# The sampling of the four-group deformable layer as one unrolled sequence of 64 tiles, three patch slots and four hat slots

**Trace summary.** One profiled execution on the slowest core, in us unless ns is written; L12 is line 12 of the kernel. 1 busy time (PEld: TensorE's weight loads), 2 busy tenths in 40 slices (PEclk: granted clock), 3 DMA queues, 4 the chain that ended last, 5 costly groups with the idle time before them and its releaser, 6 DMA issues. The chain is left out here.

```text
span 4751.9 us, 94471 instructions
## 1 busy us (share of the span) xinstructions
PE 3758.3 (79%) x27577; PEld 3096.0 (65%) x27577; DVE 2590.7 (55%) x6540; ACT 1738.1 (37%) x4716; POOL 2042.5 (43%) x2520
## 2 busy tenths in 40 slices
PE   6999898999899765888836887777773788777777
PEld 3857564676756455878824776777772477777777
DVE  4535323344522214656614668777772466877777
ACT  3434321343322112444423444444442344444444
POOL 1312100221200112323214777777771477777776
PEclk9999756999965877989968898989886889988998
DMA  2000102000000422434467887999996788799997
GB/s 84 0 1 0 36 0 71 1 0 1 0 1 5 134 80 90 131 118 125 132 190 224 298 295 274 331 333 333 330 327 189 233 291 301 284 341 336 341 342 289
DMA packets 331554, 818.51 MB, mean 172 GB/s; under 512 B 37655, under 2 KB 134199, under 8 KB 330831
## 3 DMA queue, kind: packets, MB, share of 16 engines
q0 software_dynamic: 168192, 612.44, 35.9%
q1 hardware_dynamic: 154211, 194.94, 13.4%
q10 hardware_dynamic: 8940, 8.53, 0.6%
HBM read 735.98 MB, written 79.81 MB: 172 GB/s over the span
## 5 line engine op out<-in xcount | busy, mean ns | idle before, releaser
L1098 POOL DMA_INDIRECT v2a_arena<-table_v,v2a_idx_now x576 | 722.1, 1254 | 227.2 <-issue 118.3
L1098 POOL DMA_INDIRECT v2b_arena<-table_v,v2b_idx_now x576 | 716.2, 1243 | 219.0 <-issue 118.6
L1297 DVE SCALAR_TENSOR_TENSOR v2b_val<-v2b_arena,v2b_wt_now,v2b_val 128x256 f32<-128x256 f32 x1728 | 698.5, 479 | 175.9 <-ACT v2b_val L1170 169.1
L1297 DVE SCALAR_TENSOR_TENSOR v2a_val<-v2a_arena,v2a_wt_now,v2a_val 128x256 f32<-128x256 f32 x1728 | 698.7, 479 | 174.5 <-ACT v2a_val L1170 171.8
L1253 PE MATMUL v2b_banks<-v2b_val_t,v2b_w_tap 128*128 128x128 f32 x4608 | 629.4, 290 | 7.5 <-ACT v2b_val_t L1179 7.4
L1253 PE MATMUL v2a_banks<-v2a_val_t,v2a_w_tap 128*128 128x128 f32 x4608 | 630.6, 290 | 4.5 <-ACT v2a_val_t L1179 4.5
L1253 PEld LDWEIGHTS v2a_banks<-v2a_val_t,v2a_w_tap 128*128 128x128 f32 x4608 | 595.9, 207 | 8.5 <-ACT v2a_val_t L1179 6.4
L1253 PEld LDWEIGHTS v2b_banks<-v2b_val_t,v2b_w_tap 128*128 128x128 f32 x4608 | 593.2, 206 | 12.3 <-ACT v2b_val_t L1179 10.0
L1865 DVE TENSOR_REDUCE att_neg_max<-att_banks 128x1 f32<-128x308 f32 (+2 forms) x428 | 226.9, 530 | 520.5 <-PE att_banks L1747 503.1
L1592 POOL COPY att_v_now<-att_area 96x308 f32 (+2 forms) x164 | 77.1, 470 | 999.4 <-PE att_banks L1747 715.7
L1666 ACT ACTIVATE att_prob<-att_banks,att_neg_max 128x240 f32<-128x240 f32 (+2 forms) x556 | 270.1, 489 | 447.3 <-DVE att_neg_max L1865 447.2
(11 more groups left out here) (252 smaller groups left out, 5632.9 us busy)
## 6 DMA issues: line engine op xcount, KB each, us to landing
v_got<-values_v SPq DMA_DIRECT2D x512, 100.0 KB
att_area<-in_x SPq DMA_DIRECT2D x32, 512.0 KB, 4.8
v2a_xc<-x SPq DMA_DIRECT2D x32, 512.0 KB, 5.6
table_v<-v2a_tok SPq DMA_DIRECT2D x64, 256.0 KB, 4.0
v2b_xc<-x SPq DMA_DIRECT2D x32, 512.0 KB, 5.9
table_v<-v2b_tok SPq DMA_DIRECT2D x64, 256.0 KB, 4.0
v2a_arena<-table_v,v2a_idx_now POOLq DMA_INDIRECT x576, 6.0
v2b_arena<-table_v,v2b_idx_now POOLq DMA_INDIRECT x576, 6.2
```

Source lines behind the costliest of these rows:

```text
L1098: nc.gpsimd.indirect_dma_start(got[:, s, t], None, elements, bass.IndirectOffsetOnAxis(idx_now[:, q, t:t + 1], 0)).then_inc(gathered[s][t ...
L1297: nc.vector.scalar_tensor_tensor(val[:, s, t], got[:, s, t, C * j:C * j + C], wt_now[:, q, t, j:j + 1], val[:, s, t], ALU.mult, ALU.add).t ...
```

**Starting point.**

| | before |
|---|---|
| median of three runs | 4752.94 us |
| lowest, highest | 4751.21, 4762.57 us |
| profiled execution, own time | 4753.54 us |
| its span in the profile | 4751.9 us |
| TensorE matmul busy | 3758.3 us (79%) |
| VectorE busy | 2590.7 us (55%) |
| ScalarE busy | 1738.1 us (37%) |
| GpSimd busy | 2042.5 us (43%) |
| first `turn` matmul, last `blend` matmul start | 1832.5, 2385.5 us |
| mean granted TensorE clock of the run | 0.851 |

**Reference program.**

```python
# xp: the normalized image as (n, L, c); G = 4 groups, K = 9 taps
value = (xp @ w_value + b_value).reshape(n, h, w, G, CG)
om = (xp @ w_om + b_om).reshape(n, L, G, 3 * K).transpose(0, 2, 1, 3)
off, mask = om[..., :2 * K].reshape(n, G, L, K, 2), om[..., 2 * K:]
py, px = base_y + off[..., 1], base_x + off[..., 0]
sampled = _dcnv4_sample(value, py, px, mask, h, w)      # bilinear, zero outside, summed over the taps
out = sampled.transpose(0, 2, 1, 3).reshape(n, L, c) @ w_out + b_out
out = batch_norm(out)                                   # fixed mean and variance
x = x + out * jax.nn.sigmoid(out)
```

**Change tried.** The loop over the images is gone from all five engines: one Python loop unrolls all 64 tiles, and addresses are fixed numbers instead of offsets by the loop's register. The patches get a third slot; the hats get a fourth, and their preparation runs three tiles ahead instead of two and goes on across the border between the images. The pipeline of results also goes on across it.

```diff
-    HATS = 3
+    HATS = 4
+    WINDOWS = 3
...
-        self.window = lay(2, SUBS, C)
+        self.window = lay(self.WINDOWS, SUBS, C)
...
-    def bodies(self, eng):
-
-        with eng.Fori(0, B) as b:
-            yield b, NTILE * b
-
-    def slot_uses(self, b, v):
-
-        return NCHUNK // 2 * b + v // 2
+    def slot_uses(self, n):
+
+        return n // TPC // 2
...
-        for b, n0 in self.bodies(sp):
-            for t in range(NTILE):
-                v, q, u = t // TPC, t % TPC, t % 2
-                sp.wait_ge(s["used"], 2 * (n0 + t) + 2)
-                row, col = QR * v + SUB * (q // 2), SUB * SUBS * (q % 2)
-                for sx in range(SUBS):
-                    src = values[bass.ds(b, 1), row:row + WR, col + SUB * sx:col + SUB * sx + WC, :]
-                    sp.dma_start(self.window[0:self.CELLS, u, sx], src.rearrange("a y x c -> (a y) x c")).then_inc(self.window_loaded[u], 16)
-                if q == 1:
-                    sp.wait_ge(self.out_stored[v % 2], 16 * self.slot_uses(b, v) + 16)
-                    sp.dma_start(self.m["xc"][:, v % 2], image_chunk(x_in, b, v)).then_inc(self.res_loaded[v % 2], 16)
-                if q == TPC - 1 and v > 0:
-                    self.store(sp, x_out, b, v - 1)
-            self.store(sp, x_out, b, NCHUNK - 1)
+        for n in range(B * NTILE):
+            b, t = divmod(n, NTILE)
+            v, q, u = t // TPC, t % TPC, n % self.WINDOWS
+            if n >= self.WINDOWS:
+                sp.wait_ge(s["used"], 2 * (n - self.WINDOWS) + 6)
+            row, col = QR * v + SUB * (q // 2), SUB * SUBS * (q % 2)
+            for sx in range(SUBS):
+                src = values[b, row:row + WR, col + SUB * sx:col + SUB * sx + WC, :]
+                sp.dma_start(self.window[0:self.CELLS, u, sx], src)\
+                    .then_inc(self.window_loaded[u], 16)
+            if q == 1:
+                sp.wait_ge(self.out_stored[v % 2], 16 * self.slot_uses(n) + 16)
+                sp.dma_start(self.m["xc"][:, v % 2], image_chunk(x_in, b, v)).then_inc(self.res_loaded[v % 2], 16)
+            if q == TPC - 1 and n >= TPC:
+                self.store(sp, x_out, n // TPC - 1)
+        self.store(sp, x_out, B * NCHUNK - 1)
...
-        def distances(n0, t):
-
-            n, u = n0 + t, t % self.HATS
-            pool.wait_ge(s["outers"], 4 * n + (8 if t < 2 else 4))
+            return self.m["om"][:, n, :].rearrange("p (g o) -> p g o", g=4)
+
+        def distances(n):
+
+            u = n % self.HATS
+            pool.wait_ge(s["outers"], 4 * n + 4)
...
-        for b, n0 in self.bodies(pool):
-            distances(n0, 0)
-            distances(n0, 1)
-            for t in range(NTILE):
-                masks(n0 + t, t % self.HATS)
-                if t + 2 < NTILE:
-                    distances(n0, t + 2)
+        for n in range(self.HATS - 1):
+            distances(n)
+        for n in range(B * NTILE):
+            masks(n, n % self.HATS)
+            if n + self.HATS - 1 < B * NTILE:
+                distances(n + self.HATS - 1)
...
-        dve.sem_inc(s["outers"], 12)
+        dve.sem_inc(s["outers"], 16)
...
-        for b, n0 in self.bodies(dve):
-            for t in range(NTILE):
-                n, u = n0 + t, t % self.HATS
-                dve.wait_ge(s["hats"], n + 1)
-                for g in range(4):
-                    if g % 2 == 0:
-                        dve.wait_ge(s["turned"], 2 * n + g // 2 + 1)
-                    for ky in range(3):
-                        taps = slice(K2 * g + 3 * ky, K2 * g + 3 * ky + 3)
-                        dst = self.outer[:, (4 * t + g) % self.OUTERS, self.SPAN * ky:self.SPAN * ky + self.PITCH]
-                        dst = dst.rearrange("p (t w) -> p t w", t=3)[:, :, 0:WC * TR].rearrange("p t (r c) -> p t r c", c=WC)
-                        ins = nc.vector.tensor_tensor(
-                            dst[:, :, :, 0:TC], self.hat_y[u][:, taps].unsqueeze(3).to_broadcast([P, 3, TR, TC]),
-                            self.hat_x[u][:, taps].unsqueeze(2).to_broadcast([P, 3, TR, TC]), ALU.mult)
-                    ins.then_inc(s["outers"], 1)
-                    if g == 1 and t >= 3:
-                        self.result(dve, stats, b, n0, t - 3)
-            for t in range(NTILE - 3, NTILE):
-                self.result(dve, stats, b, n0, t)
-
-    def result(self, dve, stats, b, n0, t):
+        for n in range(B * NTILE):
+            u = n % self.HATS
+            dve.wait_ge(s["hats"], n + 1)
+            for g in range(4):
+                if g % 2 == 0:
+                    dve.wait_ge(s["turned"], 2 * n + g // 2 + 1)
+                for ky in range(3):
+                    taps = slice(K2 * g + 3 * ky, K2 * g + 3 * ky + 3)
+                    dst = self.outer[:, (4 * n + g) % self.OUTERS, self.SPAN * ky:self.SPAN * ky + self.PITCH]
+                    dst = dst.rearrange("p (t w) -> p t w", t=3)[:, :, 0:WC * TR].rearrange("p t (r c) -> p t r c", c=WC)
+                    ins = nc.vector.tensor_tensor(
+                        dst[:, :, :, 0:TC], self.hat_y[u][:, taps].unsqueeze(3).to_broadcast([P, 3, TR, TC]),
+                        self.hat_x[u][:, taps].unsqueeze(2).to_broadcast([P, 3, TR, TC]), ALU.mult)
+                ins.then_inc(s["outers"], 1)
+                if g == 1 and n >= 3:
+                    self.result(dve, stats, n - 3)
+        for n in range(B * NTILE - 3, B * NTILE):
+            self.result(dve, stats, n)
...
-            pe.wait_ge(s["outers"], 4 * n + 2 * pair + 14)
...
+            pe.wait_ge(s["outers"], 4 * n + 2 * pair + 18)
...
-                pe.wait_ge(self.window_loaded[u], 16 * SUBS * (NTILE // 2 * b + t // 2 + 1))
+                pe.wait_ge(self.window_loaded[w], 16 * SUBS * (n // self.WINDOWS + 1))
...
-        for b, n0 in self.bodies(pe):
-            for t in range(NTILE + 1):
-                if t < NTILE:
-                    turn(n0, t, 0)
-                if t > 0:
-                    apply(b, n0, t - 1, 1)
-                if t < NTILE:
-                    turn(n0, t, 1)
-                    apply(b, n0, t, 0)
-                if t > 0:
-                    blend(n0, t - 1)
+        for n in range(B * NTILE + 1):
+            if n < B * NTILE:
+                turn(n, 0)
+            if n > 0:
+                apply(n - 1, 1)
+            if n < B * NTILE:
+                turn(n, 1)
+                apply(n, 0)
+            if n > 0:
+                blend(n - 1)
...
-        for b, n0 in self.bodies(act):
-            shape_hats(n0, 0)
-            shape_hats(n0 + 1, 1)
-            for t in range(NTILE + 2):
-                if t < NTILE:
-                    keep_mix(n0, t, 0)
-                if 1 <= t <= NTILE:
-                    keep_samples(n0, t - 1)
-                if t >= 2:
-                    gates(n0, t - 2)
-                if t < NTILE:
-                    keep_mix(n0, t, 1)
-                if t + 2 < NTILE:
-                    shape_hats(n0 + t + 2, (t + 2) % self.HATS)
+        last = B * NTILE
+        for n in range(self.HATS - 1):
+            shape_hats(n, n)
+        for n in range(last + 2):
+            if n < last:
+                keep_mix(n, 0)
+            if 1 <= n <= last:
+                keep_samples(n - 1)
+            if n >= 2:
+                gates(n - 2)
+            if n < last:
+                keep_mix(n, 1)
+            if n + self.HATS - 1 < last:
+                shape_hats(n + self.HATS - 1, (n + self.HATS - 1) % self.HATS)
```

More of the change, by code:

```diff
@@ L188, in __init__ @@
             "gated", "final", "counted")}
-        self.window_loaded = [k.sem(f"near_window_loaded{u}") for u in range(2)]
+        self.window_loaded = [k.sem(f"near_window_loaded{u}") for u in range(self.WINDOWS)]
         self.res_loaded = [k.sem(f"near_res_loaded{u}") for u in range(2)]
         self.out_stored = [k.sem(f"near_out_stored{u}") for u in range(2)]
-    def bodies(self, eng):
-        with eng.Fori(0, B) as b:
-            yield b, NTILE * b
-    def slot_uses(self, b, v):
-        return NCHUNK // 2 * b + v // 2
+    def slot_uses(self, n):
+        return n // TPC // 2
     def tap(self, slot, t):
@@ L210, in sync, with store @@
             sp.sem_inc(self.out_stored[u], 16)
-        for b, n0 in self.bodies(sp):
-            for t in range(NTILE):
-                v, q, u = t // TPC, t % TPC, t % 2
-                sp.wait_ge(s["used"], 2 * (n0 + t) + 2)
-                row, col = QR * v + SUB * (q // 2), SUB * SUBS * (q % 2)
-                for sx in range(SUBS):
-                    src = values[bass.ds(b, 1), row:row + WR, col + SUB * sx:col + SUB * sx + WC, :]
-                    sp.dma_start(self.window[0:self.CELLS, u, sx], src.rearrange("a y x c -> (a y) x c")).then_inc(self.window_loaded[u], 16)
-                if q == 1:
-                    sp.wait_ge(self.out_stored[v % 2], 16 * self.slot_uses(b, v) + 16)
```

(63 more changed lines are left out.)

**Forecast.** Sync-queue patch issues were taken to hold up TensorE in the sampling: 65 us idle less some 10 that stay is 55, plus about 4 for the slow restart, so 4753 - 59 = 4694 us, range 4678 to 4718.

**Effect.** Run time went down by 1.7%.

| | before | after |
|---|---|---|
| median | 4754.81 us (4 runs) | 4675.13 us (4 runs) |
| lowest, highest | 4751.21, 4762.57 us | 4668.44, 4678.55 us |
| ratio, 95% interval | | 0.9829, 0.9812 to 0.9846 |
| profiled execution, own time | 4753.54 us | 4675.66 us |
| its span | 4751.9 us | 4674.0 us |

The account below looks back on a forecast made before the run.

Parts of the forecast that it names:

- patches paced by the sync queue: Inside the images: sixteen issues take 15.5 us, eight take 7.8 us of a tile of about 8.35, so TensorE waits.
- TensorE would set the pace afterwards: Sampling after the change: issues of 0.82 us, 6.6 a tile plus image transfers, against about 7.65 us of TensorE work.
- 65 us of idle TensorE: Four-group sampling before the change: 53 us idle inside the images and 12 at the seam.
- let 10 stay: Sampling: some 10 us of idle remain for short copy waits, the cold start and one more pair of GpSimd additions.
- 51.8 us of patch waits: Image bodies: the named wait of TensorE is for patches, 51.8 us in 48 waits.
- TensorE's own work: Sampling tiles: TensorE's work taken as (554 - 65)/64 = 7.65 us a tile.
- slow clock at the restart between the images: Seam between the images: the restart at a clock of 0.62 and 0.83 goes, worth about 4 us.
- what the sampling saves comes off the end: Four-group sampling, about 1819 to 2386 us: no neighbouring layer overlaps it, so its saving shortens the whole kernel.
- run ahead: Sync queue: with a third patch slot, issues no longer wait for TensorE's release of older patches and get ahead of it.
- a queue with its register work kept: Sync queue: if register work stayed, it would pace tiles at about 8.0 us, with a time near 4715 us.
- 12 us of idle time: Seam between the images: 12 of the 65 us in which TensorE idles.
- The feared lower clock: Sampling: denser stream at 0.83 instead of 0.98 turns 490 us into about 580, time 4780 us; slower given 0.03.

**Why the direction was right and the size too small.**

**The main cause.** The change made the sampling of this layer 86.5 us shorter (from 553.0 to 466.5 us), and the kernel 79.7 us faster (4754.81 to 4675.13 us, ratio 0.9829, 0.9812 to 0.9846). The main cause is that the sync queue issues a patch load in 0.853 us instead of 0.969, since an address with a fixed image number needs no register work. With the loop over the images written out on the sync queue alone, and all else as before, the sampling took 485.5 us (kernel 4691.24 us), and TensorE was busy 79.53 of 80 us inside an image, where the loop does not turn; with it written out on the other four engines alone it took 548.2 us (kernel 4750.42 us). The eight issues of a tile are 0.93 us shorter in all, and that was what TensorE waited for: its waits for patches, 51.8 us before, fell to 3.3 us with the sync queue's loop alone written out, and in the changed kernel TensorE has 0.2 us of idle time left in the whole sampling. One change at a time, the 86.5 us are 67.5 for the sync queue's loop, 4.1 for the loops of the other four engines (485.5 to 481.4 us), 10.8 for going on across the border with a fourth hat slot, and 4.1 for the third patch slot.

**What bounds the stage: right.** The prediction said that patches paced by the sync queue kept TensorE waiting, that nothing of the neighbouring layers hid this, and that TensorE would set the pace afterwards. Inside an image TensorE was busy 72.47 of 80 us before the change and 80.00 of 80 us after it.

**Idle time: counted right, with too much left over.** The prediction counted 65 us of idle TensorE and let 10 stay. Before it was 64.7, and 0.2 stayed, so 64.5 us went instead of 55. The 51.8 us of patch waits, which it put inside the images, are those of the whole sampling, with 2.5 us behind the border among them.

**TensorE's own work: the step that failed.** The prediction took the busy time of the kernel before, (554 - 65)/64 = 7.65 us a tile, as work that stays, and gave only 4 us for a slow clock at the restart between the images. In fact the same 6912 matmuls went from 488.3 to 466.3 us of busy time, 22.0 us instead of 4. Behind a wait of 1.19 us for a patch the granted clock fell to 0.50, and 18 transposes took 3.64 us instead of 2.17. With the waits the slow stretches went; a tile without a wait or a slow stretch in the trace of before took 7.24 us already. So the sampling gained 64.5 + 22.0 = 86.5 us where 55 + 4 = 59 were forecast. The 4 us for the restart between the images were near: in the trace of before the matmuls of the slow clock from 2111.82 us on took 14.47 us in sum, and the same ones at full clock elsewhere 9.75, 4.7 less. What the prediction left out were the slow stretches inside the images. With the restart kept and only the addresses fixed, the busy time was 469.2 us, 2.9 above the changed kernel. Nor does the clock follow the waits alone: with the loop written out on the other four engines and the waits left as they were (67.1 us of idle time), the same matmuls took 481.1 us, 7.2 less than before.

**Not all of it showed in the total.** In the profiled executions the code ahead of the sampling took 3.7 us longer after the change and the code behind it 4.9 us, and the median came to 4675.13 us against the forecast of 4694 and its range from 4678. The change does not touch this code, and over the eight profiled kernels its length varied by more than that: 1830.8 to 1842.6 us up to the first transpose, 2358.1 to 2376.4 us behind the last output product. So the runs do not lay these 8.6 us to the change. That what the sampling saves comes off the end holds within this scatter.

**The third patch slot: hardly needed.** The prediction gave it no price of its own, but let the issues "run ahead" by it as a condition for TensorE to set the pace. Taken out of the changed kernel it cost 4.1 us of the sampling, and added alone to the kernel before it took 14.8 us off (4741.7 us, ratio 0.9971): there the sync queue needs 8.15 us a tile for issues and image transfers, so more room helps little. The prediction's figure for a queue with its register work kept, some 8.0 us a tile, was near; the time that it gave with it, 4715 us, has the border crossed as well and was not measured.

**The border between the images.** 12 us of idle time were forecast for it. Going on across it, together with the fourth hat slot, was worth 10.8 us (481.4 us of sampling with the stop and two slots, 470.6 without the stop); the fourth hat slot alone 0.1 us (466.6 and 466.5 us). The prediction expected nothing of it but at the border, and there it gave nothing either.

**The feared lower clock: the opposite came.** The rival that a denser stream would be granted less gave 4780 us. After the change the granted clock is 1.00 in every slice from 1860 to 2300 us.

**What to carry to other kernels.**

Add up a queue's issue time as if it were an engine: eight issues of 0.97 us in a tile of 8.35 us are a saturated engine, and the 0.12 us that a register in the address adds to each decided the stage; a sync queue with hardly any wait is the sign to look for (1.4 us in 160 before the change). Before giving such a queue more buffers, make each issue shorter, as by fixed addresses. Fewer and larger transfers were not tried here. When idle time of TensorE goes, count its busy time at the duration that undisturbed tiles show, not at the sum in the profile, as this contains what the slow clock added behind each wait.

**What the runs showed of the hardware.**

- An issue by the sync queue with a register in its address took 0.778 us, with 0.037 us of register arithmetic and a move of 0.038 us beside it, 0.969 us from one to the next; with a fixed address 0.763, and 0.853 from one to the next. Transfers went at 155 GB/s with a DMA share of 0.51 after the change, so the DMA engines were not the limit. The Trainium skill, "DMA: Bandwidth & Descriptors", section "Issuing engines are not separate DMA queues", says that the time to initiate a DMA "is usually small relative to the DMA itself"; here one issue took 0.969 us, and eight of them in a row for each tile were the limit of the stage.
- About 2 us after a wait of TensorE of 1.19 us had ended, the granted clock was 0.50, while in the kernel whose sync queue alone kept its loop TensorE idled 10.87 of 80 us (from 1900 to 1980 us) and was granted 1.00 throughout. In the kernel before it idled 7.53 us in the same stretch and was granted 0.96. The amount of idle time alone did not decide it; what does is left open.
- How far ahead the hats are prepared moved time between GpSimd and VectorE. The next rows are groups by line (busy us, mean ns | idle before) from 1900 to 2060 us, four hat slots first, three hat slots second:

```profile
L282 DVE TENSOR_TENSOR v_got<-v_got 128x192 f32<-128x192 f32 x264 | 72.7, 350 | 0.0
L248 POOL TENSOR_TENSOR v_got<-v_om,v_near_y 128x288 f32<-128x288 f32 x22 | 43.5, 1979 | 88.3 <-DVE v_got L282 88.3
```

```profile
L282 DVE TENSOR_TENSOR v_got<-v_got 128x192 f32<-128x192 f32 x263 | 93.4, 422 | 10.0 <-POOL v_got L258 10.0
L248 POOL TENSOR_TENSOR v_got<-v_om,v_near_y 128x288 f32<-128x288 f32 x22 | 21.9, 995 | 8.7 <-DVE v_got L282 8.7
```

  The same outer product took VectorE 350 or 422 ns, and the same addition GpSimd 1979 or 995 ns, by when they met; in the median of the kernel before, the addition took 0.70 us. The Trainium skill, "GPSIMD Engine Reference", section "Specifications", has the two share their SBUF interfaces, with contention where a VectorE instruction has two SBUF inputs, as the outer product has; the trace agrees that they slow each other. It cost nothing here, as TensorE set the pace in both.
